# Mixture of experts in split fp32: the third down sum in two buffers, added by GpSimd in the fourth expert

### Which function is being tuned?

```python
g = jnp.einsum('bsd,edf->ebsf', h, Wg)
u = jnp.einsum('bsd,edf->ebsf', h, Wu)
expert_outs = jnp.einsum('ebsf,efd->ebsd', jax.nn.silu(g) * u, Wd)
expert_output = jnp.einsum('be,ebsd->bsd', gating_probs, expert_outs)
shared = jnp.einsum('bsf,fd->bsd', jax.nn.silu(h @ Sg) * (h @ Su), Sd)
x = x + (1.0 - sg) * expert_output + sg * shared
```

### Which lines change?

`u3_sum` gets two buffers, used by group parity. The two additions of it to `acc` leave DVE's second pair for POOL, which makes them in the first two pairs of the fourth expert (`add_u3`), for groups 1 and 2; that expert leaves POOL's loop. The store of a finished group is issued two experts later. On DVE the final additions of banks q2 and q3 take the place of the `u3_sum` additions, ahead of the second `u4`, where they stood behind `tap(7)`; `add(1)` in the opening pair of group 1 moves from behind that `u4` to ahead of it.

```diff
+U3_EXPERT = 3
-        u3_sum = sb("u3_sum", [P, TOKENS])
+        u3_sum = sb("u3_sum", [P, 2, TOKENS])
...
-                with sp.Fori(1, 2) as e:
+                with sp.Fori(1, U3_EXPERT + 1) as e:
                     for k in range(CHUNKS):
                         fetch(g, e, k)
                 store(g - 1)
-                with sp.Fori(2, EXPERTS) as e:
+                with sp.Fori(U3_EXPERT + 1, EXPERTS) as e:
...
+            def add_u3(g, t):
+
+                pool.wait_ge(tapped[7], g * PER_PAIRS)
+                pool.wait_ge(finished[5 if t else 4], g)
+                a = acc[:, 2 * g + t, 1, :]
+                nc.gpsimd.tensor_tensor(a, u3_sum[:, g % 2], a, ALU.add).then_inc(u3_added, 1)
...
-                with pool.Fori(X_EXPERTS, EXPERTS) as e:
+                for j in range(PAIRS):
+                    h_pair(g, U3_EXPERT, j)
+                    if g > 1 and j < 2:
+                        add_u3(g - 1, j)
+                with pool.Fori(U3_EXPERT + 1, EXPERTS) as e:
                     for j in range(PAIRS):
                         h_pair(g, e, j)
...
                 if number == 7 and first:
-                    after(dve, u3_added, 2 * (g - 1))
-                    ins = nc.vector.tensor_copy(u3_sum[:], side_ps[:])
+                    after(dve, u3_added, 2 * (g - 2))
+                    ins = nc.vector.tensor_copy(u3_sum[:, g % 2], side_ps[:])
...
                 if not opening:
                     tap(6, gp, pc - 1, False)
+                if opening:
+                    add(1)
                 if first and g > 1:
                     finish_q(5, gp, [acc[:, 2 * gp + 1, c, :] for c in range(DC)])
                 if second and g > 1:
-                    dve.wait_ge(tapped[7], (g - 1) * PER_PAIRS)
-                    dve.wait_ge(finished[4], g - 1)
-                    for t in range(2):
-                        a = acc[:, 2 * (g - 1) + t, 1, :]
-                        plus(a, u3_sum[:], a).then_inc(u3_added, 1)
+                    finish_q(2, g - 1, [acc[:, 2 * (g - 1), 0, :]])
+                    finish_q(3, g - 1, [acc[:, 2 * (g - 1) + 1, 0, :]])
                 u4(nb, kb)
                 if not opening:
                     form_lo_of(B21, pc)
                     tap(7, gp, pc - 1, is_first(ep, jp))
-                else:
-                    add(1)
-                if second and g > 1:
-                    finish_q(2, g - 1, [acc[:, 2 * (g - 1), 0, :]])
-                    finish_q(3, g - 1, [acc[:, 2 * (g - 1) + 1, 0, :]])
```

More of the change, by code:

```diff
@@ L617, in _ @@
                 a = acc[:, 2 * (GROUPS - 1) + t, 1, :]
-                nc.gpsimd.tensor_tensor(a, u3_sum[:], a, ALU.add).then_inc(u3_added, 1)
+                nc.gpsimd.tensor_tensor(a, u3_sum[:, (GROUPS - 1) % 2], a, ALU.add).then_inc(u3_added, 1)
         @block.tensor
@@ L1257, in tap @@
                 if number == 7 and first:
-                    after(dve, u3_added, 2 * (g - 1))
-                    ins = nc.vector.tensor_copy(u3_sum[:], side_ps[:])
+                    after(dve, u3_added, 2 * (g - 2))
+                    ins = nc.vector.tensor_copy(u3_sum[:, g % 2], side_ps[:])
                 else:
-                    into = {1: acc[:, 2 * g, 0, :], 6: acc[:, 2 * g + 1, 0, :], 7: u3_sum[:]}[number]
+                    into = {1: acc[:, 2 * g, 0, :], 6: acc[:, 2 * g + 1, 0, :], 7: u3_sum[:, g % 2]}[number]
                     ins = plus(into, side_ps[:], into)
```

### Where does the old version spend its time?

One profiled execution on the slowest core, in us unless ns is written; L12 is line 12 of the kernel. 1 busy time (PEld: TensorE's weight loads), 2 busy tenths in 40 slices (PEclk: granted clock), 3 DMA queues, 4 the chain that ended last, 5 costly groups with the idle time before them and its releaser, 6 DMA issues.

```text
span 2115.2 us, 33896 instructions
## 1 busy us (share of the span) xinstructions
PE 2098.2 (99%) x9183; PEld 1717.6 (81%) x9183; DVE 1448.4 (68%) x2632; ACT 1301.9 (62%) x2335; POOL 1607.8 (76%) x1438
## 2 busy tenths in 40 slices
PE   8999999999999999999999999999999999999999
PEld 6888888888788888888878888888888888888887
DVE  6666666666666666666676666666667666666666
ACT  6777777777566555555556655555555555555555
POOL 6988887878388777777778887777777777777776
PEclk9999999999999999999999999999999999999999
DMA  6876767666555454455454554455455455445443
GB/s 244 303 254 223 251 227 246 229 240 226 194 209 206 179 209 192 174 206 200 173 201 191 195 209 192 175 206 200 173 200 202 170 223 207 173 193 208 179 185 142
DMA packets 122745, 433.93 MB, mean 205 GB/s; under 512 B 13760, under 2 KB 41792, under 8 KB 122688
## 3 DMA queue, kind: packets, MB, share of 16 engines
q1 hardware_dynamic: 122688, 433.32, 54.5%
HBM read 329.85 MB, written 103.28 MB: 205 GB/s over the span
## 4 chain that ended last, share of the span: by engine, by line
PE 97%; DVE 1%; POOL 1%; issue 0%; DMA 0%; ACT 0%; SPq 0%; DVEq 0%; ACTq 0%; POOLq 0%
PE chain_ps L626 15%; PE chain_ps L628 14%; PE chain_ps L627 14%; PE down_ps L628 8%; PE down_ps L626 8%; PE down_ps L627 8%; PE p_ps L626 6%; PE p_ps L628 6%; PE p_ps L627 6%; PE side_ps L628 4%; PE side_ps L627 4%; PE side_ps L626 4%; DVE acc L1172 1%; DMA w_raw<-w 0%; POOL w_raw L413 0%
## 5 line engine op out<-in xcount | busy, mean ns | idle before, releaser
L408 POOL TENSOR_TENSOR h_forms<-h_t,h_forms 128x512 fp32r<-128x512 f32 x429 | 560.6, 1324 | 272.3 <-ACT h_forms L1027 272.3
L626 PE MATMUL chain_ps<-x_hi,gate_forms 128*128 128x512 f32 x1080 | 423.7, 392 | 2.2 <-DVE p_ps L1172 1.0
L628 PE MATMUL chain_ps<-x_hi,gate_forms 128*128 128x512 f32 x1080 | 421.2, 390 | 0.0
L627 PE MATMUL chain_ps<-x_lo,gate_forms 128*128 128x512 f32 x1080 | 420.7, 390 | 0.0
L408 POOL TENSOR_TENSOR h_t<-h_b,h_t 128x512 f32<-128x512 f32 x214 | 312.4, 1460 | 79.2 <-DVE h_b L1166 63.6
L1172 DVE TENSOR_TENSOR p_ps<-tap_p,chain_ps 128x512 f32<-128x512 f32 x216 | 150.4, 696 | 251.1 <-PE chain_ps L628 251.1
L1044 ACT COPY chain_ps<-chain_ps 128x512 f32<-128x512 f32 x216 | 123.1, 570 | 288.1 <-DVE h_a L1166 201.3
L1027 ACT CAST h_forms<-h_t 128x512 fp32r<-128x512 f32 x429 | 267.2, 623 | 13.5 <-POOL h_t L408 2.1
L408 POOL TENSOR_TENSOR w_lo<-w_raw,w_hi 128x1152 fp32r<-128x1152 f32 (+2 forms) x74 | 191.9, 2594 | 79.3 <-ACT w_hi L922 78.8
L626 PEld LDWEIGHTS chain_ps<-x_hi,gate_forms 128*128 128x128 f32 x1080 | 202.5, 188 | 59.9 <-ACT chain_ps L1044 7.4
L628 PEld LDWEIGHTS chain_ps<-x_hi,gate_forms 128*128 128x128 f32 x1080 | 202.7, 188 | 43.4
(11 more groups left out here) (114 smaller groups left out, 4877.0 us busy)
## 6 DMA issues: line engine op xcount, KB each, us to landing
gate_forms<-kept_gate SPq DMA_DIRECT2D x216, 896.0 KB, 7.4
down_forms<-kept_down SPq DMA_DIRECT2D x108, 896.0 KB, 4.6
kept_gate<-w_hi SPq DMA_DIRECT2D x72, 448.0 KB, 2.5
kept_gate<-w_lo SPq DMA_DIRECT2D x72, 448.0 KB, 3.0
w_raw<-w SPq DMA_DIRECT2D x72, 256.0 KB, 3.3
w_raw<-w SPq DMA_DIRECT2D x72, 128.0 KB, 3.0
kept_down<-d_hi SPq DMA_DIRECT2D x36, 256.0 KB, 2.9
kept_down<-d_lo SPq DMA_DIRECT2D x36, 256.0 KB, 2.9
```

Of the source, the lines that this page charges most:

```text
L408: return nc.gpsimd.tensor_tensor(dst, a, b, ALU.subtract)
L626: nc.tensor.matmul(bank, w_high, hi, start=start, stop=False, **on)
L627: nc.tensor.matmul(bank, w_high, lo, start=False, stop=False, **on)
L628: return nc.tensor.matmul(bank, w_low, hi, start=False, stop=stop, **on)
```

### How long did it take before?

| | us |
|---|---|
| median of three runs | 2117.51 |
| lowest and highest run | 2117.34, 2117.58 |
| the profiled execution's own time | 2117.01 |
| its span | 2115.2 |
| PE busy | 2098.2 (99%) |
| DVE busy | 1448.4 (68%) |
| ACT busy | 1301.9 (62%) |
| POOL busy | 1607.8 (76%) |

### What was expected?

The prediction took TensorE to bound the kernel, with idle time to win at the three group openings: 0.7 + 1.26 + 0.44 = 2.4 us. It forecast 2115.1 us, 0.11% less, range 2114.3 to 2116.7.

### Did it help?

The kernel needs nearly the same time, 0.15% less.

The changed kernel takes 2114.18 us (median of 20 runs, 2112.5 to 2115.35); the kernel before, in 20 runs beside it, 2117.38 us (2115.97 to 2119.16). The ratio is 0.9985 with a 95% interval of 0.9979 to 0.9991: 3.2 us, or 0.15%, faster.

A forecast was written before the change was run, and what follows sets the result against it.

The forecast's parts named there:

- TensorE bounds the kernel, and the gain lies at the group openings: Outside start and tail, TensorE was said to idle only at the three group openings, 2.67 us in all.
- The size of the two later openings: Openings of groups 2 and 3: all of PE's idle time there, 1.26 and 0.44 us, was to be won.
- The claim that the lost time so read was all that the change could win: No matmul is removed, so the 2.67 us PE lost at the three openings was about all to win.
- The first opening: Opening of group 1: DVE's 1.22 us addition moves ahead of u4, where DVE waited anyway; 0.7 of 0.97 us won.
- The forecast that the time stays within 0.2%: Whole kernel: chance 0.96 of a time within 0.2%, 0.02 of faster by over 0.2%, 0.02 of slower.
- PSUM additions in the place of the third sum's: Second opening, ahead of u4: a 1.27 us pair replaces one of 2.87 us, so u4 comes 1.6 us earlier.
- The POOL additions cost nothing: Fourth expert of two groups: four additions of about 1.30 us delay T2's sum 0.8 us, within 1.3 us slack.
- The strongest way to the other side: POOL additions stretch to about twice their length, each delaying T2 0.8 us past the slack; four cost 3.2 us: 2118.3 us.

### Why was the prediction right in direction and short in size?

**The main cause of the 3.2 us.** At the openings of groups 2 and 3 TensorE waited three times each for VectorE (DVE), which had four additions of the group before in its queue between the sums that TensorE needs: once for the sum `u4`, once for a PSUM bank to be read out, once for the first up prefix sum `up1`. The time lost, counted by the distances between matmul starts, was 2.06 and 1.23 us; after the change there is no such gap, and the two stages, each from one opening to the next (the last to the last `u4`), are 1.94 and 1.33 us shorter. Both halves of the change are needed. With only the third sum's additions moved to GpSimd (POOL), and the bank additions left behind the q7 copy, the two stages are together 1.63 us shorter, and 1.07 and 1.06 us are still lost at the openings by matmul starts. With the banks added first but the third sum still on DVE, behind the q7 copy, they are 0.57 us longer. With both they are 3.27 us shorter.

**TensorE bounds the kernel, and the gain lies at the group openings: right.** PE is busy 99% of the span before and after, and the stage of group 1, where nothing was won, kept its length (530.33 and 530.35 us).

**The size of the two later openings, put at 1.26 + 0.44 us from the idle share of PE: too small by half.** This is the step that failed and put the time outside the range. A matmul is recorded 0.39 us long while the next starts after 0.227 us, so the first 0.16 us of every late start shows as busy, and the matmul behind a stop comes 0.07 to 0.11 us late as well. Three stops per opening make 0.8 us that the busy time hides. Counted by starts the two terms are 2.06 + 1.23 = 3.29 us, and the stages became 1.94 + 1.33 us shorter. The claim that the lost time so read was all that the change could win fell with it.

**The first opening, put at 0.7 us for moving DVE's 1.22 us addition ahead of `u4`: wrong, 0.0 us.** The addition did vanish into DVE's idle time, as said. But the next step on DVE, the low form of the activation h_a, then waited 1.13 us for ScalarE's high form of it, which ends when the addition had ended (564.90 and 564.95 us in the kernel before). With this move alone the kernel took 2116.76 us against 2116.80, and the distance from that `u4` to the next matmul that needs `up1` stayed 3.17 us. The step that failed here was to take away the last thing ahead of a wait without asking which of its other inputs came just as late.

**The two misses had opposite signs.** The prediction summed 0.7 + 1.26 + 0.44 = 2.4 us; measured by stage it is 0.0 + 1.94 + 1.33 = 3.3 us. That the time came within 0.12 us of the range is therefore in part luck: with the first term at nothing, the other two as read would have given 1.7 us. The forecast that the time stays within 0.2% held for the median ratio, 0.9985; its interval, 0.9979 to 0.9991, reaches just beyond.

**PSUM additions in the place of the third sum's take 1.27 us as a pair and not 2.87: right (1.28).** The prediction read both lengths from the rows; the traces show the reason too. Timeline of POOL and of DVE at group 2 in the kernel before, then the same of group 3:
```profile
1091.75 1.30 POOL L408 TENSOR_TENSOR h_forms<-h_t,h_forms 128x512 fp32r<-128x512 f32 x1
1093.00 1.76 POOL L408 TENSOR_TENSOR h_t<-h_a 128x512 f32<-128x512 f32 x1
...
1092.43 1.17 DVE L1172 TENSOR_TENSOR acc<-u_sum,acc 128x512 f32<-128x512 f32 x1
```
```profile
1610.78 1.29 POOL L408 TENSOR_TENSOR h_t<-h_a 128x512 f32<-128x512 f32 x1 [0.27 <-DVE h_a L1166]
...
1611.15 1.47 DVE L1172 TENSOR_TENSOR acc<-u_sum,acc 128x512 f32<-128x512 f32 x1
...
1612.54 0.68 DVE L1172 TENSOR_TENSOR acc<-u_sum,acc 128x512 f32<-128x512 f32 x1
```
At group 2 the first addition of the third sum ends at 1093.60 us, 0.55 us after the POOL operation that was running when it began, the second at 1095.30, 0.54 us after POOL's next. At group 3 the first took 1.47 us and ended 0.55 us after POOL's; the second had no POOL operation beside it and took 0.68 us. The Trainium skill, SBUF — State Buffer, section SBUF: two separate sides, says that a DVE operation with two SBUF inputs and a POOL operation that reads SBUF lock the same port pair, so that the one that starts later stands still. The rows agree, and the additions that read PSUM took 0.67 to 0.70 us throughout, also beside POOL: the pair of bank additions at group 3 in the kernel before took 1.27 us from 1614.94 on, next to a POOL operation of 1.28 us from 1614.81 on.

**The POOL additions cost nothing: right, though for a narrower margin than was said.** Each took 1.28 to 1.30 us, unstretched, and PE waited for none. The prediction gave them 1.3 us of slack, up to TensorE's use of the T2 form. The real limit is on ScalarE: its cast of T4, another of POOL's sums of h, waits for POOL, and the silu that TensorE needs stands behind that cast. That silu had 0.79 us to spare before the change and has 0.19 us after it. With the POOL additions doubled it had none, each of the four cost about 0.9 us, and the two stages were 3.5 us longer: the whole gain was gone. The strongest way to the other side that the prediction named (stretched POOL additions) would thus have cost a little more than the 3.2 us it was given (four times 1.3 us more work cost 3.5), and by another route.

### What carries over to other kernels?

Where TensorE is the bound, read what a wait costs from the distance between matmul starts against the unhindered distance, and not from the idle or busy time of the engine: here the two differed by almost two to one (3.29 against 1.70 us). Before an operation is moved off a path, look up when every other input of the next step arrives; if one arrives at the same moment, the move is worth nothing. Work moved to an engine with idle time has to be followed through the in-order queues behind it: the limit may be an unrelated operation that stands behind a cast on a third engine.

### What did the runs show of the hardware?

TensorE's granted clock near the start of the kernel varies between executions, and with it the time. The clock has two levels, 1.2 and 2.4 GHz. From 43 to 51 us it was granted 0.79 of the full one in the profiled execution before the change, 0.57 in the one after, and 1.00 in three of the experiments. The share in the first two is a mean over stretches at either level. The first `u4` sum of group 1 came at 556.53 us before and at 558.08 after the change; of the three with 1.00 it came at 555.31 and 555.35 in two, and at 556.76 in the third, whose first matmul started 0.84 us later than the kernel before's. So 1.55 us, half as much as the gain, came together before the code that the change touches. Why the clock fell in some executions and not in others stays open: in the first 20 us PE was busy 13.25 us before the change, 13.27 after it, and 13.30 in the run with the POOL additions doubled, which had no fall.

Runs of one kernel differed by 3 us in 20, so that a part of the change worth 1.5 us is told by its stages in the trace and not by its time.
